# SyncE fetches 16 sender tiles by row instead of 11; GpSimd works in rows of two units

## The diff under test

`SP_UNITS` now holds places 5, 10 and 15 of each body of 16 units (16 tiles instead of 11); SyncE's lane has three buffers, and each pair of units has three batches of 16 row fetches, one ahead of the load and two behind it. The lists of row numbers have a tensor of their own, one per place. `ROW` goes from 1 to 2 and `AHEAD` from 5 to 6: eight scatters, then up to eight gathers. `sender` keeps 8 units instead of 16.

```diff
@@ -39,14 +39,14 @@
 FULL = E // ROWE
 TILES = UNITS * G
 PAIRS = UNITS // 2
-AHEAD = 5
+AHEAD = 6
 EARLY = 4
 NARROW = 8
-ROW = 1
+ROW = 2
 APACE = 8
 APART = 2
 RING = 8
-SRING = 16
+SRING = 8
 SKIPPED = G + 1
 FIRST = 10
 REST_UNITS = UNITS - FIRST
@@ -54,7 +54,11 @@
 BODY = 16
 BODIES = (UNITS - IN_LOOP) // BODY
 LAST = IN_LOOP + BODY * BODIES
-SP_UNITS = tuple(range(IN_LOOP + 5, UNITS, BODY // 2))
+SP_PLACES = (5, 10, 15)
+SP_UNITS = tuple(u for u in range(IN_LOOP, UNITS) if (u - IN_LOOP) % BODY in SP_PLACES)
+SP_BETWEEN_COPIES = 2
+SP_LISTS = (SP_UNITS[2::3], SP_UNITS[3::3], SP_UNITS[4::3])
+SP_PARTS = 3
 SP_ROWS = 16
 ROW_BYTES = D * 4
 ACT_UNITS = tuple(range(IN_LOOP + BODY - 1, LAST, BODY))
@@ -79,7 +83,7 @@
 ROUNDS = 3
 SSTEPS = 5 + 3 * ROUNDS
 RSQRT_BITS = float(0x5f3759df)
 
 
@@ -145,9 +149,17 @@
         meet = sb("meet", [1, 3, TILES])
         meet_too = sb("meet_too", [1, 3, TILES])
 
-        sp_ids = meet[:, :, :].rearrange("p a t -> p (a t)").bitcast(I32)[:, 0:(len(SP_UNITS) - 2) * P].rearrange("p (t e) -> p t e", e=P)
-        act_ids = meet_too[:, :, :].rearrange("p a t -> p (a t)").bitcast(I32)[:, 0:len(ACT_UNITS) * P].rearrange("p (t e) -> p t e", e=P)
-        ID_LISTS = ((sp_ids, SP_UNITS[2:], G - 1, BODY // 2), (act_ids, ACT_UNITS, G - 2, BODY))
+        row_ids = sb("row_ids", [1, len(SP_UNITS) - SP_BETWEEN_COPIES + len(ACT_UNITS), P], I32)
+
+        def id_lists():
+
+            at = 0
+            for units, i, apart in [(units, G - 1, BODY) for units in SP_LISTS] + [(ACT_UNITS, G - 2, BODY)]:
+                yield row_ids[:, at:at + len(units), :], units, i, apart
+                at += len(units)
+
+        ID_LISTS = tuple(id_lists())
+        act_ids = ID_LISTS[len(SP_LISTS)][0]
         piece_int = sb("piece_int", [1, UNITS], I32)
         pieces = sb("pieces", [1, UNITS])
         meet_unit = sb("meet_unit", [1, UNITS])
@@ -177,7 +189,7 @@
         basis_all = sb("basis_all", [P, TILES, NB])
 
         sender = sb("sender", [P, SRING, G, D])
-        by_row = sb("by_row", [P, 3, D])
+        by_row = sb("by_row", [P, 4, D])
         basis = sb("basis", [P, 2, G * NB])
         dst_now = sb("dst_now", [P, 2, G])
         basisT = sb("basisT", [G * NB, 2, P])
@@ -255,7 +267,7 @@
         pool_passed = sem("pool_passed")
         sp_passed = sem("sp_passed")
         gathered = [[sem(f"gathered{b}_{i}") for i in range(G)] for b in range(2)]
-        row_in = [sem(f"row_in{b}") for b in range(3)]
+        row_in = [sem(f"row_in{b}") for b in range(4)]
         basis_staged = sem("basis_staged")
         basisT_ps = sem("basisT_ps")
         senderT_ps = sem("senderT_ps")
@@ -352,7 +364,7 @@
             missing = 2 if v % 2 == SKIPPED // G and i == SKIPPED % G else 0
             return slot_done[v % 2][i], 16 * (v // 2 + 2 - missing)
 
-        LANES = ((SP_UNITS, G - 1, (0, 1)), (ACT_UNITS, G - 2, (2,)))
+        LANES = ((SP_UNITS, G - 1, (0, 1, 2)), (ACT_UNITS, G - 2, (3,)))
 
         def row_slot(u, i):
 
@@ -443,7 +455,6 @@
 
             def load_ids():
 
-                sp.wait_ge(scatter_tables, 1)
                 for ids, units, i, apart in ID_LISTS:
                     row = UNITS - 3 - (units[0] - 2) // G * G - i - apart * (len(units) - 1)
                     column0 = (units[0] - 2) % G * P
@@ -457,7 +468,7 @@
             for h in range(PIECES_FIRST // 2, PIECES // 2):
                 for b in range(2):
                     copy(h, b)
-                if 2 <= h < 2 + 2 * P // SP_ROWS:
+                if 2 <= h < 2 + SP_BETWEEN_COPIES * P // SP_ROWS:
                     u = SP_UNITS[(h - 2) * SP_ROWS // P]
                     single_rows(sp, mybir.EngineType.SP, u, G - 1, ids_of(u, G - 1), (h - 2) * SP_ROWS % P, SP_ROWS)
                 if h == 1:
@@ -495,14 +506,17 @@
                 order = sp.value_load(dense_orders[0:1, bass.ds(at, 1)], min_val=0, max_val=2 * CHUNKS - 2)
                 return [(order // 4, b, (order // 2 if b else order) % 2) for b in range(2)]
 
-            def rows_of(first, j, step):
-
+            def rows_of(j, part):
+
+                k, step = part // (P // SP_ROWS), part % (P // SP_ROWS)
+                ids, units = ID_LISTS[k][0:2]
+                if isinstance(j, int) and j >= len(units):
+                    return
                 if step == 0:
-                    sp.wait_ge(senderT_ps, first + BODY * j - BODY + 1)
+                    sp.wait_ge(senderT_ps, units[0] + BODY * j - BODY + 1)
                     sp.sem_inc(sp_passed, 1)
-                at = SP_UNITS[2:].index(first) + BODY // (BODY // 2) * j
-                ids = sp_ids[:, bass.ds(len(SP_UNITS) - 3 - at, 1), :].rearrange("p t e -> p (t e)")
-                rows_at(sp, mybir.EngineType.SP, first, G - 1, ids, SP_ROWS * step, SP_ROWS)
+                starts = ids[:, bass.ds(len(units) - 1 - j, 1), :].rearrange("p t e -> p (t e)")
+                rows_at(sp, mybir.EngineType.SP, units[0], G - 1, starts, SP_ROWS * step, SP_ROWS)
 
             def pair(j, rows=None):
                 if not isinstance(j, int) or j < PAIRS - 1:
@@ -510,25 +524,24 @@
                         with sp.If(now):
                             store(h, b)
                 if rows is not None:
-                    rows_of(*rows)
+                    rows_of(rows[0], rows[1])
                 for h, b, now in orders_of(j + NORM_AFTER):
                     with sp.If(now):
                         landed(j)
                         load(h, b)
                 if rows is not None:
-                    rows_of(rows[0], rows[1], rows[2] + 1)
-
-            half_body = P // SP_ROWS // 2
-            sp.wait_ge(ids_scaled, len(ID_LISTS))
+                    for part in range(1, SP_PARTS):
+                        rows_of(rows[0], rows[1] + part)
+
+            sp.wait_ge(ids_scaled, 1)
             for j in range(IN_LOOP // 2):
                 pair(j)
             with sp.Fori(0, BODIES - 1) as j:
                 for m in range(BODY // 2):
-                    first = SP_UNITS[2 + m // half_body]
-                    pair(IN_LOOP // 2 + BODY // 2 * j + m, (first, j, 2 * (m % half_body)))
-            for j in range(LAST // 2 - BODY // 2, PAIRS):
-                m = j - (LAST // 2 - BODY // 2)
-                pair(j, (SP_UNITS[-1], 0, 2 * m) if m < half_body else None)
+                    pair(IN_LOOP // 2 + BODY // 2 * j + m, (j, SP_PARTS * m))
+            for m in range(PAIRS - (LAST - BODY) // 2):
+                more = m < BODY // 2 and SP_PARTS * (m + 1) <= 2 * P // SP_ROWS + SP_PARTS - 1
+                pair((LAST - BODY) // 2 + m, (BODIES - 1, SP_PARTS * m) if more else None)
             done = sp.value_load(done_count[0:1, 0:1], min_val=0, max_val=CHUNKS)
             half = sp.value_load(done_half[0:1, 0:1], min_val=0, max_val=CHUNKS // 2 - 1)
             with sp.If(done % 2):
@@ -999,7 +1012,7 @@
                                    ).then_inc(act_pre, 1)
                     act.wait_ge(act_pre, 5)
             act.wait_ge(tables, 1)
-            act.wait_ge(ids_scaled, len(ID_LISTS))
+            act.wait_ge(ids_scaled, 1)
             with act.Fori(0, BODIES) as j:
                 for m in range(BODY // 2):
                     pair(IN_LOOP // 2 + BODY // 2 * j + m, IN_LOOP + 2 * m, j)
@@ -1185,8 +1198,7 @@
             def scale_ids():
 
                 dve.wait_ge(ids_in, 16 * len(ID_LISTS))
-                for ids, units, i, apart in ID_LISTS:
-                    dve.tensor_scalar(ids, ids, float(ROW_BYTES), None, ALU.mult).then_inc(ids_scaled, 1)
+                dve.tensor_scalar(row_ids[:, :, :], row_ids[:, :, :], float(ROW_BYTES), None, ALU.mult).then_inc(ids_scaled, 1)
 
             def equal_receivers(u, k):
                 b = k % 2
```

More of the change, by code:

```diff
@@ L81 @@
 RSQRT_BITS = float(0x5f3759df)
-assert E <= FULL * ROWE + 3 * P and UNITS % 2 == 0 and AHEAD <= FIRST <= SRING and BODY % SRING == BODY % RING == 0 and (FIRST - 2) % G == 0 and FIRST % 16 == 10 % 16 and (UNITS - 2) % G == 0 and UNITS <= P and FULL == UNITS - 1 and FULL >= 96
+assert E <= FULL * ROWE + 3 * P and UNITS % 2 == 0 and AHEAD <= SRING and AHEAD <= FIRST and BODY % SRING == BODY % RING == 0 and (FIRST - 2) % G == 0 and FIRST % 16 == 10 % 16 and (UNITS - 2) % G == 0 and UNITS <= P and FULL == UNITS - 1 and FULL >= 96
 assert NORM_AFTER > STATS_AFTER and IN_LOOP // 2 > NORM_AFTER and sum(ACT_ROWS) == P and CHUNKS % 2 == 0 and PIECES % 2 == 0 and N % PIECE == 0 and N - CHUNK - (CHUNKS - 1) * STEP in range(REST + 1)
```

## What the kernel has to compute

```python
xs = s @ W_up0 / 32 ** 0.5                      # s, v: the scalar and vector parts of x
xv = einsum('nmc,mk->nkc', v, W_up1) / 32 ** 0.5
ss, vv = xs[senders], xv[senders]               # a random row of x for every edge
m0 = w[:, 0] * ss                               # w: a three-layer MLP of the edge's length
m1 = w[:, 1][:, :, None] * ss[:, :, None] * Y1[:, None, :]
m2 = w[:, 2][:, :, None] * vv
m3 = w[:, 3] * (einsum('emc,ec->em', vv, Y1) / SQ3)
msg = segment_sum(concatenate(...), receivers)  # then W_out0, W_out1, / 16
x = layernorm(x + msg)
```

## Baseline

| what | value |
|---|---|
| median of three runs | 1259.38 us |
| the profiled execution's time | 1257.91 us |
| its span in the profile | 1255.9 us |
| mean granted TensorE clock | 0.813 |
| GpSimd busy | 992.7 us (79%) |
| TensorE busy, matmul | 986.5 us (79%) |
| VectorE / ScalarE busy | 699.2 / 544.9 us |
| scatters (`acc`) by GpSimd | 391, 623.0 us busy, mean 1593 ns |
| gathers (`sender`) by GpSimd | 375, 366.1 us busy, mean 976 ns |
| row fetches by SyncE / ScalarE | 1408 / 640, 0.5 KB each |

### Profiler output for the unedited kernel

The page is one execution under the profiler, slowest core; times in us unless marked ns, Lnnn a source line. Parts: engine busy times, 40 slices in busy tenths (PEclk is TensorE's granted clock), DMA queues, the critical chain, the costliest instruction groups (busy, mean ns, idle before and its releaser), DMA issues.

```text
span 1255.9 us, 29523 instructions
## 1 busy us (share of the span) xinstructions
PE 986.5 (79%) x6210; PEld 907.8 (72%) x6210; DVE 699.2 (56%) x2924; ACT 544.9 (43%) x1427; POOL 992.7 (79%) x792
## 2 busy tenths in 40 slices
PE   4968887888888887888878778888787778778870
PEld 3867876777777776787777677777677778778870
DVE  6775334465466366356556555546546746646532
ACT  4543323245444435435534525444444443544531
POOL 6578888888888888888878888878888888888885
PEclk8879779787877789778887978788778887888785
DMA  5566765444434544543543453444443454452334
GB/s 149 174 163 185 186 168 137 113 71 99 96 73 97 126 71 98 116 81 70 125 98 71 99 122 73 97 115 81 101 94 75 101 121 70 99 124 43 68 68 89
DMA packets 84960, 132.05 MB, mean 105 GB/s; under 512 B 17308, under 2 KB 69935, under 8 KB 84133
## 3 DMA queue, kind: packets, MB, share of 16 engines
q0 software_dynamic: 68304, 50.25, 29.3%
q1 hardware_dynamic: 13866, 77.99, 17.3%
q10 hardware_dynamic: 2603, 1.81, 0.5%
HBM read 78.35 MB, written 77.24 MB: 124 GB/s over the span
## 4 chain that ended last, share of the span: by engine, by line
POOL 43%; issue 27%; DMA 22%; POOLq 5%; PE 1%; DVE 1%; ACT 1%; SPq 0%; ACTq 0%
POOL acc L621 26%; DMA acc<-msg,index 21%; POOL sender L591 17%; POOLq L597 3%; POOLq L619 1%; POOLq L602 1%; DMA total<-in_dst_dram 0%; POOLq L620 0%; PE ps_msg L760 0%; PE ps_sum L748 0%; PE ps_up L728 0%; ACT vec_all L839 0%; DMA total<-acc 0%; POOLq L92 0%; ACT basis_all L845 0%
## 5 line engine op out<-in xcount | busy, mean ns | idle before, releaser
L621 POOL DMA_INDIRECT acc<-msg,index x391 | 623.0, 1593 | 132.3 <-issue 110.3
L591 POOL DMA_INDIRECT sender<-in_x_dram,index x375 | 366.1, 976 | 119.0 <-issue 102.2
L748 PEld LDWEIGHTS ps_sum<-same,mid 128*128 128x128 f32 x1568 | 260.5, 243 | 12.5 <-DVE mid L1254 3.0
L748 PE MATMUL ps_sum<-same,mid 128*128 128x128 f32 x1568 | 264.3, 325 | 2.7 <-DVE mid L1254 2.7
L760 PE MATMUL ps_msg<-outw,sumT 128*128 128x64 f32 x1568 | 231.9, 313 | 0.0
L760 PEld LDWEIGHTS ps_msg<-outw,sumT 128*128 128x128 f32 x1568 | 228.1, 231 | 0.0
L1239 DVE TENSOR_TENSOR wts<-ps_wts,bias 128x512 f32<-128x512 f32 x98 | 67.7, 691 | 262.2 <-PE ps_wts L735 261.4
L707 PE MATMUL ps_sT<-ident,sender 128*128 128x128 f32 x376 | 92.2, 310 | 135.4 <-DMA sender<-in_x_dram,index 134.6
L1229 DVE TENSOR_TENSOR proj<-ps_up,vec_all 128x384 f32<-128x384 f32 x98 | 54.4, 555 | 235.1 <-PE ps_up L728 215.6
L877 ACT COPY sumT<-ps_sum 128x512 f32<-128x512 f32 x196 | 115.0, 587 | 161.3 <-PE ps_sum L748 160.9
L707 PEld LDWEIGHTS ps_sT<-ident,sender 128*128 128x128 f32 x376 | 51.0, 145 | 165.7 <-DMA sender<-in_x_dram,index 157.3
(11 more groups left out here) (148 smaller groups left out, 1076.3 us busy)
## 6 DMA issues: line engine op xcount, KB each, us to landing
acc<-in_x_dram SPq DMA_DIRECT2D x40, 625.0 KB, 4.5
total<-acc SPq DMA_DIRECT2D x30, 832.0 KB, 4.7
out_dram<-normed SPq DMA_DIRECT2D x29, 832.0 KB, 3.6
by_row<-in_x_dram SPq DMA_DIRECT2D x1408, 0.5 KB
by_row<-in_x_dram ACTq DMA_DIRECT2D x640, 0.5 KB
acc<-msg,index POOLq DMA_INDIRECT x391, 3.3
sender<-in_x_dram,index POOLq DMA_INDIRECT x375, 2.5
out_dram<-normed ACTq DMA_DIRECT2D x1, 832.0 KB, 3.5
```

The source lines that it names most:

```text
L591: pool.indirect_dma_start(sender[:, u % SRING, i, :], None, x, bass.IndirectOffsetOnAxis(ap=index[:, u, 0, i:i + 1], axis=0)).then_inc(fet ...
L621: pool.indirect_dma_start(acc, bass.IndirectOffsetOnAxis(ap=index[:, v, 1, i:i + 1], axis=0), msg[:, v % RING, i, :], None, compute_op=ALU.add
L748: mm = pe.matmul(ps_sum[r][:, i, h, :], mid[:, b, 2 * r + i, P * h:P * (h + 1)], same[:, b, 2 * r + i, :], start=True, stop=True)
```

## Timing with the edit

Change in run time: -1.0%.

The changed kernel took 1247.7 us (median of 9 runs, 1246.55 to 1250.59) against 1261.04 us of the kernel before in 10 runs: ratio 0.9898, 95% interval 0.9884 to 0.9911, that is 13.3 us less.

What follows compares the result with a forecast made beforehand. GpSimd's indirect transfers were taken to set the end; 6.2 us for gathers plus 9 for fewer rows minus 3 at the start gave 12 to 13 us less, so 1246 us, range 1240 to 1262.

Steps and rivals of the forecast that it cites:

- Five gathers at 1.24 us each, 6.2 us: On GpSimd, five gathers are removed; a later gather costs 0.94 + 0.30 = 1.24 us, so 6.2 us go.
- Fewer rows, 9 us: On GpSimd, about 45 fewer rows of scatters and gathers are begun, about 0.2 us each, giving 9 us.
- Start of the kernel, 3 us against: At the start unit 1's scatters precede the gathers of units 4 to 7; GpSimd waits for unit 1's message, 3 us lost.
- SyncE falls behind by at most 1.6 us a pair and this is absorbed: In the loops SyncE needs about 26.0 us a pair, GpSimd 24.4; the lag is absorbed and made good in the last six pairs.
- the 60 us that the forecast let pass: SyncE's total lag over the 38 pairs of the loops, some 60 us, expected to be absorbed.
- The path named as the strongest way to a slower kernel: Late chunks hold VectorE, then TensorE and scatters; SyncE's 26.0 us a pair sets part of the loop; slower by over 0.5%: 0.14.
- The price of 1272 us: Forecast time, near 1272 us, if SyncE's slack is too short and its pace rules part of the loop.

## Review

### Why the prediction was right, and where a term was off

**The main cause.** GpSimd sets the end of this kernel before and after, and the gain is GpSimd's work that went away. Its scatters and gathers with the idle time just before each take 12.3 us less in the profile, and the span is 12.1 us shorter. The forecast sum was 12 to 13 us and 1246 us in all, reckoned from 1259.38 us; measured were 13.3 us less than 1261.04 us, that is 1247.7 us.

**Five gathers at 1.24 us each, 6.2 us: right.** With the 16 tiles but GpSimd's old order the kernel took 1251.55 us against 1259.65; the gathers with their idle time fell by 5.5 us, the scatters kept their mean (1594 ns against 1593). Another 2.6 us of that gain are shorter waits at the start of the kernel, a term that the forecast didn't have and whose cause is open.

**Fewer rows, 9 us: somewhat too high, and the split was wrong.** A row is a series of scatters or of gathers without a change between them, and its first transfers are dearer; twice as many units a row halve their number. With the order alone changed the kernel took 1253.0 us against 1259.65, 6.65 us less. By the forecast's own lines, 45 fewer rows save 6.3 us of scatters (0.14 us a row) and 4.5 us of gathers (0.1 us a row), taken together as 9. In fact scatters gave 7.8 us in that run (mean 1573 ns against 1593) and gathers nothing (367.4 us against 366.1); with 16 tiles the order gave 7.7 us of scatters and 1.8 us of gathers. The step that failed: a late gather of a row of four, 0.94 us, was taken as the price of each late gather in a row of eight. In rows of eight the third to eighth gathers average 0.95 to 0.97 us in the changed kernel. Most of them still take 0.94 to 0.95 us; but 20 of 174 take over 1.0 us, up to 1.25, where in rows of four of the kernel before 3 of 152 did, and that eats most of what 45 fewer first gathers save. It shows with the 11 tiles of the kernel before as well (16 of 174), and with SyncE's row fetches made one DMA a batch (20 of 174), so SyncE's additional fetches are not the cause; what is was not settled.

**Start of the kernel, 3 us against: about right.** The forecast took it that GpSimd's first scatters, now ahead of more gathers, wait for the messages of unit 1. In the first 100 us the idle time before scatters is 3.2 us more with the new order than with the old where both have the 16 tiles, and 2.4 us more where both have the 11 of before. In the whole change the shorter waits that came with the 16 tiles hide this: there only 0.5 us of the 2.2 us more idle time lies in the first 100 us. The trace names the waits otherwise, as one for the copy into `acc` (3.02 us) and one for an earlier scatter (1.88 us).

**SyncE falls behind by at most 1.6 us a pair and this is absorbed: right, but much nearer to the edge than the forecast said.** The forecast had SyncE at 26.0 us a pair and GpSimd at 24.4. SyncE took 25.63 us and never waited between 500 and 1100 us, where it had waited 150 us before; GpSimd took 24.67. That is 1.0 us a pair, some 37 us over the 38 pairs (an estimate). With SyncE's 16 fetches of a batch made one DMA the kernel was no faster (1250.04 us; its start was longer, and after the first 64 scatters it gained 1.7 us on the changed kernel). So the lag costs at most some 2 us. But one more 512-byte fetch a batch took the kernel to 1278.12 us and four more to 1377.16 us: SyncE's last fetches came 38.7 and 143.5 us later and the spans grew by 31.1 and 131.3 us. What was left was 8 to 12 us. So the kernel absorbs some 45 to 49 us of lag in all (an estimate, 37 us and what was left), and not the 60 us that the forecast let pass. That almost nothing was lost is in part luck, since the lag came out smaller than forecast: of a lag of 60 us some 11 to 15 us would have reached the end by this estimate, and the gain would have been gone.

The reason for the small slack is a step that the forecast left out. It looked at the loads, which run four pairs ahead of VectorE, and at the rows, five pairs ahead. What gives first is the store. `normed` has two buffers, and ScalarE may not normalise a chunk before the store of two chunks earlier has landed. With one fetch more a batch ScalarE waited 126.3 us for stores, TensorE up to 24.3 us at a time for the copy of `basisT` that stands behind the normalisation in ScalarE's order, and GpSimd's idle time before scatters rose from 134.5 to 166.9 us. In the changed kernel ScalarE already waits 34.8 us for stores, in waits of up to 10.2 us, all absorbed between TensorE and the scatters.

The path named as the strongest way to a slower kernel, SyncE's pace, was therefore the right rival. Its entrance was not the one named, late chunks that hold VectorE: with one fetch more a batch VectorE waited 34.2 us for chunks against 22.1, ScalarE 126.3 us for stores against 34.8. Only with four more do late chunks weigh too (104.9 us). The price of 1272 us belongs to a case that no run has, but that SyncE's time per pair sets the pace once the slack is gone is shown: reckoned before the runs, SyncE would take 26.6 us a pair with one fetch more and 29.5 with four, and GpSimd's waits for late messages come at 26.7 us a pair (837.74 to 1051.37 us, 8 pairs) and 29.5 (667.06 to 1139.40 us, 16 pairs).

The Trainium skill, in Perfetto Trace Analysis, section DMA Optimizations, says that spreading DMAs over sync, scalar and GPSIMD may help when building descriptors is what an engine is busy with. This case agrees: GpSimd's indirect transfers were the bound, and five of them fewer gave about 5.5 us. In DMA: Bandwidth & Descriptors, section Issuing engines are not separate DMA queues, the Trainium skill calls the time that it takes to initiate a DMA usually small relative to the DMA itself. No view here gives how long a row fetch takes to land, so this comparison can't be checked. But that time decides here: 16 fetches of 512 bytes keep SyncE for 5.1 us, 0.32 us each, and one more a batch cost 30 us.

### What to carry to other kernels

When work moves from a saturated engine to one that only issues DMAs, reckon the second engine's time per period by its issue times and compare it with the first one's period. If it is longer, look for every buffer that it must free or fill, and take the shortest of those slacks: here that was the store of the results and not the loads or the rows. SyncE without a single wait in its list was at its limit here, though it cost almost nothing yet: of the next 39 us of its work 31 reached the end. Starting rows of like transfers less often is a gain of its own, but it must be read for each kind: scatters gave it (7.8 us), gathers gave little or nothing.

### What the runs showed of the hardware

- In rows of eight scatters the first took 1.63 us on the mean, the second 1.58, the six behind them 1.56 to 1.57 us. Mainly the start of a row is dearer.
- The third to eighth gathers of a row of eight averaged 0.95 to 0.97 us, the third and fourth of a row of four 0.946 us in the kernel before (0.951 with the 16 tiles). Most are as short as before; more of them are single long ones.
- A batch of 16 row fetches of 512 bytes takes SyncE 5.11 us to issue, and five batches in a row took 34.40 us, so about 2.2 us stand between two batches (an estimate).
- Where the copies into `acc` followed one another every 6 us instead of every 9, with 262 GB/s instead of 174 between 60 and 110 us, GpSimd's idle time before scatters was 2.4 us more, and the 64th scatter began 5.3 us later. That the copies are the cause was not tested alone.
- Writing the load of 16 row numbers twice left no trace in the time (1247.29 us) or in the number of instructions in the profile (30885 in both).
